# Selective-scan kernel: every fourth injected product formed on GpSimd, and the second layer's silu in two stretches

### What is the reference?

```python
def step(h, inp):
    x_t, dt_t, B_t, C_t = inp
    dA = jnp.exp(dt_t[:, :, None] * A[None])
    h = h * dA + dt_t[:, :, None] * B_t[:, None, :] * x_t[:, :, None]
    y = jnp.einsum('bin,bn->bi', h, C_t)
    return (h, y)
...
xn = _layernorm(x, axis=-1)
s = _L0_attn_ref(xn, ...)          # conv, silu, scan, gate by silu, projection
g = _silu(_L0_ffn_ref(xn, ...))    # 16 small experts, top 4
x = x + s * g
xn = _layernorm(x, axis=-1)
s = _L1_attn_ref(xn, ...)          # the same with its own scan and a norm after the gate
g = _silu(_L1_ffn_ref(xn, ...))    # 8 experts, top 1
x = x + s * g
```

### What was edited?

Units with k % 4 == 3 no longer use TensorE for B nor VectorE for the inject. A DMA broadcasts the row of B into the SBUF tile that was decay[3] (B and C rows now lie together in DRAM), GpSimd multiplies it by u two units ahead, and ScalarE writes the decay of that unit into the free b_ps buffer in PSUM one unit ahead instead of three. The scan reads its decay from PSUM and its inject from SBUF. In the second layer's plan the silu of x stands at unit 12 and that of z and g at 19 (one stretch at 18 before), in the first layer's both at 11 (12 before); several fills of the front move with it, and the softplus steps by a unit.

```diff
...
             [(0, "tr0", 1), (1, "tr1", 1), (2, "logits", 1), (4, "x00", 1), (6, "x01", 1), (7, "ranks", 1), (9, "x10", 1),
-             (11, "x11", 1), (13, "z0", 1), (15, "z1", 1), (16, "z2", 1), (17, "z3", 1), (20, "dt00", 1), (21, "dt01", 1),
-             (22, "proj0", 1), (23, "proj1", 1), (24, "dt10", 1), (25, "dt11", 1)],
+             (11, "x11", 1), (12, "z0", 1), (14, "z1", 1), (16, "dt00", 1), (17, "z2", 1), (18, "z3", 1), (19, "dt01", 1),
+             (20, "proj0", 1), (22, "proj1", 1), (23, "dt10", 1), (25, "dt11", 1)],
         ]
...
             [(3, "yT0", 0), (3, "yT1", 1), (4, "yT2", 0), (4, "yT3", 1), (6, "out0", 1), (8, "out1", 1)],
-            [(3, "yT0", 1), (5, "yT2", 1), (8, "yT1", 1), (10, "yT3", 1), (12, "out0", 1), (14, "out1", 1)],
+            [(3, "yT0", 1), (5, "yT2", 1), (8, "yT1", 1), (10, "yT3", 1), (13, "out0", 1), (15, "out1", 1)],
         ]
...
-        AFTER_B = [{13, 15, 17, 19, 21, 23, 25}, {3, 8, 13, 15}]
-        BLOCKS_AFTER_B = {20, 21}
+        AFTER_B = [{13, 15, 17, 19, 21, 23, 25}, {3, 8, 14, 16}]
+        BLOCKS_AFTER_B = {14, 20, 21}
         FIRST_LOGITS, FFN_AT = 11, (12, 2)
...
         E_LOAD, E_STATS, E_RSTD, E_NORM = 25, 27, 28, 29
-        S_GATE, S_Z = (6, 2), (12, 18)
-        S_REST, S_SP, S_U = 24, (22, 26), 26
-        S_ADD = (9, 20)
+        S_GATE, S_SILU_X = (6, 2), (11, 12)
+        S_SILU_Z, S_MUL, S_ADD = (11, 19), 21, (9, 22)
+        S_REST, S_SP, S_U = (24, 23), ((22, 26), (21, 26)), (26, 25)
...
                 sp.wait_ge(rows_ready, 2 * g + 2)
-                sp.dma_start(c_dram[q], proj_rows[r + NS:r + 2 * NS, :]).then_inc(c_stored, 16)
+                sp.dma_start(bc_dram[q], proj_rows[r:r + 2 * NS, :]).then_inc(c_stored, 16)
             if layer == 1 and k == UNITS - 1:
...
                     at_least(act, c_stored, 16 * g)
-                    at_least(act, b_ready, UNITS * (g - 1))
+                    at_least(act, b_ready, (UNITS - UNITS // 4) * (g - 1))
                 cols = slice(t * HALF, (t + 1) * HALF)
...
-        def act_silu(act, g, like):
-            if like + 1 < 2 * SEQS:
-                B, q, layer = (g, like), (like + 1) % 2, layer_at(like + 1)
-                for name in (("z2", "z3"), ("z3",))[layer]:
-                    taken(act, B, name)
+        def act_silu(act, g, like, k):
+            f = plan(like)
+            x, z = k == S_SILU_X[f] and like + 1 < 2 * SEQS, k == S_SILU_Z[f]
+            if not x and not z:
+                return
+            B, q, layer = (g, like), (like + 1) % 2, layer_at(like + 1)
+            if x:
+                taken(act, B, "x11")
                 for c in range(CH):
...
                 i.then_inc(silu_ready, 1)
+            if z and layer is not None:
+                for name in (("z2", "z3"), ("z3",))[layer]:
+                    taken(act, B, name)
                 for n in range(2):
                     act.activation(zs[q][:, 4 * n:4 * n + 4, :], zs[q][:, 4 * n:4 * n + 4, :], ACT.Silu)
-            if layer_at(like) == 0:
+            if z and layer_at(like) == 0:
                 taken(act, (g - 1, like - 1) if like != 1 else (g - 1, 1), "values7")
                 act.activation(g_tok[like % 2][:, :, :], g_tok[like % 2][:, :, :], ACT.Silu).then_inc(g_ready, 1)
-            if layer_at(like - 1) == 1:
+            if z and layer_at(like - 1) == 1:
                 act.wait_ge(gathered, 16 * TILES * (g - SEQS))
...
             return 16 * (g * (UNITS // 4) + k // 4 + 1)
+
+        def by_pool(k):
+
+            return k % 4 == 3
+
+        def own_count(g, k):
+
+            return g * (UNITS - UNITS // 4) + (k + 1) - (k + 1) // 4
+
+        def pool_count(g, k):
+
+            return g * (UNITS // 4) + k // 4 + 1
+
+        pool_inject = decay[3]
+
+        def sp_b_row(sp, g, k, p):
+            kb = k + 3
+            if not none(g, kb) and kb < UNITS and by_pool(kb):
+                at_least(sp, scanned, count(g, kb) - 4)
+                n = kb % NS
+                sp.dma_start(pool_inject[:, :], bc_dram[p][n:n + 1, :].to_broadcast([P, LEN])).then_inc(b_row_in, 16)
+
+        def act_pool_decay(act, g, k, p, like):
+            ka = k + 1
+            if not none(g, ka) and ka < UNITS and by_pool(ka):
+                c, n = divmod(ka, NS)
+                act.wait_ge(scanned, count(g, ka) - 2)
+                act.activation(b_ps[ka % 2][:, :], dt[p][:, c, :], ACT.Exp, scale=A[layer_at(like)][:, c, n:n + 1])\
+                    .then_inc(pool_decay_ready, 1)
+
+        def pool_inject_of(pool, g, k):
+            kp = k + 2
+            if kp < UNITS and by_pool(kp):
+                c = kp // NS
+                if kp == 3:
+                    pool.wait_ge(u_ready, g + 1)
+                if kp == NS + 3:
+                    pool.wait_ge(u_rest, g + 1)
+                pool.wait_ge(b_row_in, 16 * pool_count(g, kp))
+                pool.tensor_tensor(pool_inject[:, :], u[:, c, :], pool_inject[:, :], ALU.mult).then_inc(pool_inject_ready, 1)
...
                 n = kc % NS
-                sp.dma_start(c_sb[kc % 4][:, :], c_dram[side][n:n + 1, :].to_broadcast([P, LEN])).then_inc(c_in[kc % 4], 16)
+                sp.dma_start(c_sb[kc % 4][:, :], bc_dram[side][NS + n:NS + n + 1, :].to_broadcast([P, LEN])).then_inc(c_in[kc % 4], 16)
...
             gb, kb = unit(g, k, -1)
-            if not none(gb, kb):
+            if not none(gb, kb) and not by_pool(kb):
                 side = p if kb else 1 - p
...
             ga, ka = unit(g, k, -AHEAD)
-            if not none(ga, ka) and not (like == -1 and k < UNITS - AHEAD):
+            if not none(ga, ka) and not (like == -1 and k < UNITS - AHEAD) and not by_pool(ka):
                 own = ka >= AHEAD
...
         def dve_inject(dve, g, k):
-            if none(g, k):
+            if none(g, k) or by_pool(k):
                 return
...
                 dve.wait_ge(u_rest, g + 1)
-            dve.wait_ge(decay_ready, count(g, k))
+            dve.wait_ge(decay_ready, own_count(g, k))
             if k not in POOL_BEHIND:
                 at_least(dve, weighted_ready, count(g, k) - 2)
-            dve.wait_ge(b_ready, count(g, k))
+            dve.wait_ge(b_ready, own_count(g, k))
             dve.tensor_tensor(b_ps[k % 2][:, :], u[:, c, :], b_ps[k % 2][:, :], ALU.mult).then_inc(inject_ready, 1)
...
                 return
+            if by_pool(k):
+                at_least(dve, weighted_ready, count(g, k) - 2)
+                dve.wait_ge(pool_inject_ready, pool_count(g, k))
+                dve.wait_ge(pool_decay_ready, pool_count(g, k))
+                dve.tensor_tensor_scan(hs[k % 2][:, :], b_ps[k % 2][:, :], pool_inject[:, :], 0.0, ALU.mult, ALU.add)\
+                    .then_inc(scanned, 1)
+                return
             if k in POOL_BEHIND:
                 at_least(dve, weighted_ready, count(g, k) - 2)
-            dve.wait_ge(inject_ready, count(g, k))
+            dve.wait_ge(inject_ready, own_count(g, k))
             dve.tensor_tensor_scan(hs[k % 2][:, :], decay[k % 4][:, :], b_ps[k % 2][:, :], 0.0, ALU.mult, ALU.add)\
...
                 i.then_inc(done, 1)
-            if layer == 1 and k == S_Z[1] + 1:
+            if layer == 1 and k == S_MUL:
                 taken(dve, B, "out0")
...
                 for k in range(UNITS):
+                    if 0 <= like < 2 * SEQS:
+                        sp_b_row(sp, g, k, like % 2)
                     sp_core(sp, g, k, like % 2, like)
...
                 for k in range(UNITS):
+                    if 0 <= like < 2 * SEQS:
+                        act_pool_decay(act, g, k, like % 2, like)
                     if layer_at(like) == 1:
...
                         act_prepare(act)
-                    if k == S_Z[plan(like)]:
-                        act_silu(act, g, like)
+                    act_silu(act, g, like, k)
                     if layer_at(like + 1) == 0:
...
                     if 0 <= like < 2 * SEQS:
+                        pool_inject_of(pool, g, k)
                         pool_core(pool, g, k)
...
```

More of the change, by code:

```diff
@@ L161, in build @@
         weighted = [sb(f"weighted{j}", [P, LEN]) for j in range(4)]
-        c_dram = [nc.dram_tensor(f"c_rows{q}", (NS, LEN), F32, kind="Internal").ap() for q in range(2)]
+        bc_dram = [nc.dram_tensor(f"bc_rows{q}", (2 * NS, LEN), F32, kind="Internal").ap() for q in range(2)]
         sp_a = [x_tok[:, :, :].rearrange("p a b -> p (a b)"), xn[:, :, :].rearrange("p a b -> p (a b)")]
@@ L193, in build @@
         c_in = [sem(f"c_in{j}") for j in range(4)]
-        decay_ready = sem("decay_ready")
+        decay_ready, pool_decay_ready = sem("decay_ready"), sem("pool_decay_ready")
+        b_row_in, pool_inject_ready = sem("b_row_in"), sem("pool_inject_ready")
         inject_ready = sem("inject_ready")
@@ L320, in rows @@
             return ap.rearrange("(s j p) d -> s p j d", s=SEQS, p=P)[bass.ds(s, 1)].rearrange("a p j d -> p (a j) d")
-        LAST_BACK = 23
+        LAST_BACK = 24
```

(18 more changed lines are left out.)

### What did one profiled run look like?

The page is one execution under the profiler, slowest core; times in us unless marked ns, Lnnn a source line. Parts: engine busy times, 40 slices in busy tenths (PEclk is TensorE's granted clock), DMA queues, the critical chain, the costliest instruction groups (busy, mean ns, idle before and its releaser), DMA issues.

```text
span 2497.0 us, 33904 instructions
## 1 busy us (share of the span) xinstructions
PE 1993.4 (80%) x10936; PEld 1438.6 (58%) x10936; DVE 2243.1 (90%) x2395; ACT 1366.3 (55%) x2242; POOL 1567.8 (63%) x740
## 2 busy tenths in 40 slices
PE   6787868878887868777686986978879878798686
PEld 3455646555555646555564765756656566576575
DVE  3699999999999999999998889988898899888995
ACT  3555555546455555546466474574654745647452
POOL 0456666656666666667666666656666566576764
PEclk9897989989897989989698997988979979899787
DMA  1333434334443434334465665646655656566573
GB/s 42 117 132 126 140 116 147 128 119 146 134 136 127 140 115 149 129 121 160 154 216 170 194 219 161 212 163 188 216 168 179 208 175 198 167 203 200 183 236 113
DMA packets 189111, 396.16 MB, mean 159 GB/s; under 512 B 20801, under 2 KB 105089, under 8 KB 188929
## 3 DMA queue, kind: packets, MB, share of 16 engines
q1 hardware_dynamic: 182880, 384.63, 47.9%
q0 software_dynamic: 4096, 8.40, 1.1%
q10 hardware_dynamic: 1952, 0.87, 0.1%
HBM read 370.36 MB, written 23.46 MB: 158 GB/s over the span
## 4 chain that ended last, share of the span: by engine, by line
issue 34%; POOL 27%; PE 18%; DVE 17%; DMA 2%; ACT 1%; POOLq 1%; DVEq 0%; SPq 0%; ACTq 0%
POOL weighted L944 20%; DVE hs L937 6%; DVE b_ps L929 5%; PE y_ps L896 4%; PE side_ps L493 4%; POOL sorted_x L433 2%; POOL sp_t L960 2%; PE b_ps L878 2%; DMA block_x<-sorted_x 1%; POOL g_tok L438 1%; PE side_ps L546 1%; PE side_ps L380 1%; PE side_ps L390 1%; PE side_ps L525 1%; DVE stats L692 1%
## 5 line engine op out<-in xcount | busy, mean ns | idle before, releaser
L944 POOL TENSOR_TENSOR weighted<-hs,c_sb 128x1024 f32<-128x1024 f32 x512 | 1222.3, 2389 | 798.7 <-DVE hs L937 788.4
L937 DVE TENSOR_TENSOR_SCAN hs<-decay,b_ps 128x1024 f32<-128x1024 f32 x512 | 1168.6, 2282 | 23.6 <-POOL weighted L944 3.0
L929 DVE TENSOR_TENSOR b_ps<-u,b_ps 128x1024 f32<-128x1024 f32 x512 | 620.1, 1211 | 136.1 <-PE b_ps L878 125.7
L896 PE MATMUL y_ps<-ident,weighted 128*128 128x128 f32 x4096 | 623.9, 303 | 6.4 <-POOL weighted L944 5.7
L896 PEld LDWEIGHTS y_ps<-ident,weighted 128*128 128x128 f32 x4096 | 556.6, 158 | 96.8 <-issue 31.0
L912 ACT ACTIVATE decay<-dt,A 128x1024 f32<-128x1024 f32 x512 | 585.2, 1146 | 48.1 <-DVE hs L937 47.9
L878 PE MATMUL b_ps<-parts,spread 96*128 96x512 bf16 x1024 | 342.4, 419 | 185.7 <-DVE hs L937 185.4
L878 PEld LDWEIGHTS b_ps<-parts,spread 96*128 96x128 bf16 x1024 | 89.0, 104 | 338.0 <-DVE hs L937 228.8
L493 PE MATMUL side_ps<-xnT,conv_mm 128*128 128x512 f32 x512 | 244.2, 622 | 1.6 <-ACT xnT L584 0.8
L588 ACT ACTIVATE xl<-side_ps,conv_b 128x512 f32<-128x512 f32 x64 | 44.0, 688 | 212.4 <-PE side_ps L493 212.4
L493 PEld LDWEIGHTS side_ps<-xnT,conv_mm 128*128 128x128 f32 x512 | 97.3, 200 | 106.4 <-issue 101.1
(11 more groups left out here) (167 smaller groups left out, 2824.1 us busy)
## 6 DMA issues: line engine op xcount, KB each, us to landing
c_sb<-c_rows SPq DMA_DIRECT2D x512, 512.0 KB, 3.8
expert<-in_experts SPq DMA_DIRECT2D x120, 578.0 KB, 4.8
block_x<-sorted_x SPq DMA_DIRECT2D x120, 64.0 KB, 3.6
sorted_y<-block_y SPq DMA_DIRECT2D x120, 64.0 KB, 3.6
x_tok<-in_x SPq DMA_DIRECT2D x8, 512.0 KB, 4.5
x_back<-in_x SPq DMA_DIRECT2D x8, 512.0 KB, 5.9
x<-x_back SPq DMA_DIRECT2D x8, 512.0 KB, 3.4
x_tok<-x SPq DMA_DIRECT2D x8, 512.0 KB, 4.7
```

The costliest lines, as they stand in the source:

```text
L896: mm = pe.matmul(y_ps[:, cols], weighted[kr % 4][:, cols], ident[:, :], is_transpose=True, start=(layer == 1 and n == 0 and j % 4 == 0), s ...
L929: dve.tensor_tensor(b_ps[k % 2][:, :], u[:, c, :], b_ps[k % 2][:, :], ALU.mult).then_inc(inject_ready, 1)
L937: dve.tensor_tensor_scan(hs[k % 2][:, :], decay[k % 4][:, :], b_ps[k % 2][:, :], 0.0, ALU.mult, ALU.add)\
L944: pool.tensor_tensor(weighted[k % 4][:, :], hs[k % 2][:, :], c_sb[k % 4][:, :], ALU.mult)\
```

### How fast was the old version?

| | before |
|---|---|
| time, median of 3 | 2491.98 us (2490.94 to 2493.33) |
| profiled execution: time, span | 2498.79 us, 2497.0 us |
| VectorE busy | 2243.1 us, 90% |
| TensorE busy (matmul) | 1993.4 us, 80% |
| GpSimd busy | 1567.8 us, 63% |
| ScalarE busy | 1366.3 us, 55% |
| granted TensorE clock, mean | 0.869 |

### What was expected?

The prediction took VectorE to set the pace, mostly with scans and injects. From 2492 us it took 155 for injects and 20 for spreads, added 35 for GpSimd's lag and 35 for late decay: 2387 us, range 2335 to 2450.

### Faster or slower?

Slower: a run takes 1.6% more time than it did.

The kernel became slower: 2539.39 us (median of 4 runs, 2528.58 to 2540.23) against 2492.65 us, a ratio of 1.0164 with a 95% interval of 1.0139 to 1.0188.

A forecast was written before the change was run, and what follows sets the result against it.

The forecast's parts named there:

- 128 x 1.211 us = 155 us, nearly all on the path: VectorE, both layers: 128 injects of 1.211 us leave it, saving 155 us, nearly all on the path.
- GpSimd's lag: Where softplus or u stand on GpSimd too, the two state buffers let it delay VectorE's scans: 35 us more.
- The late decay: Moved units' decay, made one unit ahead on a ScalarE that waits for second-layer convolution fills: 35 us more.
- TensorE's spread: VectorE's second-layer wait for TensorE's spread of B, 103.7 us: 128 spreads go, so perhaps 20 us less.
- I count nothing: Splitting the silu moves waits more than it removes them: counted as no gain.
- The strongest way to a slower kernel: GpSimd's lag and late decay stop the 128 moved units' scans, giving about 2530 us; any slower result had chance 0.08.

The follow-up runs named there:

- the first part of the change: Run alone: the changed kernel with the second layer's silu, fills and softplus steps put back, only every-fourth inject on GpSimd left; 2571.81 us, ratio 1.0334.

### Why was the prediction wrong?

The forecast was 2387 us, a gain of 105 us; the kernel took 2539.39 us, 47 us more than before (2492.65).

**The sum in VectorE's terms.** The forecast was 155 us less work and, net, 50 us more waiting (35 + 35 - 20). In the profiled executions busy time fell by 35.5 us and idle time rose by 75.4 us (253.9 to 329.3): 120 us of the miss lie in the first term, 25 us in the second.

**Main cause.** The product that moved to GpSimd (u times the row of B, in every fourth unit) reads SBUF, and VectorE's operations between the units wait for it, or for the product of C (weighted) that it pushes beside them. With the product left out and all else kept, the kernel took 2403.9 us: the product costs 135 us. With a write of the same tile in its place, which reads one column at a time and occupies GpSimd nearly as long (299 us in all against 326), it took 2453.7 us. So some 86 us of the 135 go with what the product reads, less whatever the 27 us of shorter occupation are worth, which was not tried; some 50 us come from GpSimd being occupied. VectorE's own times split the same way: busy 2207.6 us with the product, 2118.2 with the write, 2120.5 with neither; idle 329.3, 333.5, 281.3.

**The step that failed: "128 x 1.211 us = 155 us, nearly all on the path".** The 155 us did leave VectorE, but its busy time fell by only 35.5 us. Some 89 us hang on the product (2207.6 - 2118.2): nmr, an operation on 128 x 8 elements, has 32 us of them (2143 ns a piece with the product, 155 with the write, 263 in the kernel before), u = dt*x 16 us (3087, 2076, 1226), a step of the softplus 16 us (2846, 1833, 2071). About 30 us more came back even with no product (2120.5 against 2243.1 - 155 = 2088): there u = dt*x takes 2074 ns in the mean and the subtraction for B's rest 2796 ns, which took 1409 before. The trace of that run shows why: in seven of 16 bodies u = dt*x took 3.17 us beside the product of C, in the others 1.22 or 1.23 us. With the moved fills alone it kept 1.23 us, so it is the first part of the change that put it there. The forecast priced the work that moved and took VectorE's remaining operations to keep their lengths. It checked the scans and injects, which do keep them (2282, 2278 and 1212 ns), and not the side operations, which do not.

**Where the forecast could have seen it.** The kernel before already had such hold-ups: 128 x 8 elements of rstd took 1194 ns in the mean and 171 at the shortest, beside a GpSimd operation of the softplus. An estimate from the records (length above the shortest of the same operation, put down to the GpSimd operation that ended as the hold-up did) gives 109 us of hold-ups in the kernel before and 220 us after. The product of C accounts for 68 and 112 us of them, the new product for 47.

For these hold-ups the Trainium skill has the rule, on the page "SBUF — State Buffer", section "Who interferes with whom": "A DVE instruction with two SBUF inputs contends with a GpSimd instruction that reads SBUF", not with one that only writes, and whichever comes first blocks the other for its whole length. The trace agrees: nmr has two inputs in SBUF and ends with the product (787.12 and 787.10 us in the timeline of the changed kernel); u = dt*x beside a memset kept its 1.23 us; scan and inject, with one input in PSUM, keep their lengths beside GpSimd. The quoted sentence is not all that happened here: out_r, a step of the second layer's norm with one input in SBUF, grew from 262 to 2075 ns, and the clip of dt, with one input, took at least 2.73 us in the changed kernel and 1.45 us at its shortest with the write.

**GpSimd's lag, put at 35 us.** The mechanism was right, the size somewhat small: occupied GpSimd costs about 50 us (2453.7 - 2403.9), as idle time of VectorE (333.5 - 281.3 = 52 us). Between these two runs the waits for weighted tiles grew by 34 us (43.3 to 77.4) and those for TensorE's spread by 23 us (88.3 to 111.1). The argument that 12.0 us of GpSimd fit into 12.8 us of VectorE held in the mean. It did not hold at two units of the second layer's bodies, and there it was not softplus or u that stood in the way, as the forecast had it: of 74 us that scans and injects of the changed kernel wait for weighted tiles, 46 us lie at units 7 and 15, where two indirect DMAs of the experts, issued by GpSimd at about 1 us each, and then the new product stand ahead of the tile.

**The late decay, put at 35 us.** It is seen at 12.4 us of waits, all in the second layer, with ScalarE's decay one unit ahead; its effect on other engines wasn't measured alone.

**TensorE's spread, put at 20 us less.** VectorE's wait for it fell from 103.7 to 75.2 us in the stretch from 1300 to 2400 us that the forecast went by. Over the whole span it fell by 15 us only (125.7 to 110.6), since it rose before 1300 us.

**"I count nothing" for the split silu.** Alone it makes the kernel faster: 2480.43 against 2490.12 us, ratio 0.9958 (0.9946 to 0.9970). With the injects on GpSimd it is worth more: without it the kernel took 2571.81 us, 32 us over the whole change. There VectorE waits 191.3 us for TensorE's spreads, against 110.6 us; which of the moved steps does that was not tried.

**The strongest way to a slower kernel** was told as GpSimd's lag and the late decay stopping the scan of each moved unit. Its words (a stop of 1.5 us more than the 1.21 us saved) would give 2492 + 128 x 1.5 = 2684 us; its sum of 2530 us takes a stop of 1.5 us in all. That the time came out near 2530 us is chance: those scans waited 70.5 us for the two (58.1 + 12.4), 0.55 us each, and the larger part of the loss was VectorE busy for longer.

### What carries over to other kernels?

Before moving work from VectorE to GpSimd, list VectorE's operations that have two inputs in SBUF, and with them every group whose mean lies well above its shortest, and see in the trace what GpSimd does beside them: here each product could hold up a 0.15 us operation for 2.3 us. What decides is not the free share of GpSimd (37% idle here) but whether its new work, and the work that it pushes back, falls beside VectorE's scans and injects, which read PSUM and kept their lengths here, or beside its SBUF operations. When a busy engine loses 155 us of work and its busy time falls by 35, look first for groups with unchanged counts and a longer mean.

### What did the runs show of the hardware?

- The hold-up goes both ways and chains: sum_tok, a VectorE operation with two inputs in SBUF, stretched GpSimd's product from 2.37 to 3.33 us, and the product then held nmr for 2.30 us.
- Size does not matter to the one that waits: a product of one column on GpSimd lasted 1.17 us beside sum_tok and 0.19 us after it.
- A hold-up shows in the profile as busy time of the engine that waits, with a longer record, and not as idle time: nmr, 2143 ns in the mean, was 167 ns at its shortest.
- A memset of 128 x 1023 on GpSimd took 0.95 us against 2.37 us for a product of 128 x 1024, and beside u = dt*x on VectorE neither grew.
- ScalarE's exp into PSUM took 1119 ns, into SBUF 1147 ns, and the scan with its decay in PSUM 2278 ns against 2282 ns.
